# Six attentions in one kernel: the inside of each attention in another order

## The chip, the cores and the metric

The kernel runs on all 8 cores of one Trainium2 chip. Each core works on two of the 16 sequences by itself; nothing is exchanged. The metric is the device time of the slowest core in microseconds. Engines are TensorE (PE; its weight loads are PEld), VectorE (DVE), ScalarE (ACT), GpSimd (POOL) and SyncE (SP).

## What is computed

The reference chains four small transformer blocks over a stream `x` of 16 sequences of 64 tokens and 128 features, with a context of the same shape. There are 16 heads of 8 features, and everything is float32. In short:

```
x = x + attn(ln(x), ln(x), causal, rope) Wo            # sa0
x = x + attn(ln(x), ctx, rope) Wo                      # ca0
x = x + gelu(ln(x) W1) W2                              # ff0
x = x + attn(ln(x), ln(ctx)) Wo                        # ca1
x = x + silu(x W1) W2                                  # ff1
top 10 tokens of x: x = attn(x, ctx) Wo + bo           # ca2
x = x + attn(ln(x), ln(x)) Wo                          # sa3
x = x + attn(ln(x), ln(ctx)) Wo                        # ca3
x = x + two of eight experts(ln(x)), weighted by gates # moe
attn: softmax(q k / sqrt(8)) v, row by row and head by head
```

The 256 by 256 shapes named in the first block are the same 16 x 64 tokens as that block sees them.

## The kernel before, in words

Weights and tables come in by 20 transfers issued at the start; the last lands about 31 us in, and there is no other traffic but the output. The activations stay in SBUF with features on the partitions. Every engine has its own program, written out by hand in one function `build`; engines wait for each other by counting semaphores, and no planner moves anything. An instruction that waits holds up all that stands behind it on its engine.

There are six attentions (`ATTNS`), each of two sequences. PSUM has four banks `ps_s[:, 0:4]` for it: banks 0 and 1 belong to the first sequence, 2 and 3 to the second, one bank for each `STRIP` of eight heads. A bank's first 256 columns hold the scores (a row is a query of one half of the heads, and four slots of 64 keys stand beside each other); the other 256 take the turned scores. The steps are:

- TensorE: `bias_scores` (L854) for some, then `score` (L864), 16 passes of 32x64 tiles. A float32 matmul runs as two passes, so the profile counts two for each.
- VectorE: `shift` (L608) takes the maximum of each row and slot, 128x256 to 128x4 (L615), and subtracts it (L621). Order now: maxima of banks 0 and 1, subtraction of bank 0, maxima of banks 2 and 3, subtractions of 2 and 3.
- ScalarE: `shift` (L438) does bank 1 (`ACT_BANK`) in place of VectorE, by four activations whose bias is the negated maximum (L443).
- TensorE: `attention` (L950) turns each bank by two transposes (L961), in the order 0, 1, 2, 3, with other work for later stages put between them by `between` (L894): folded weights and biases, keys and values of coming attentions (`project_values`, L846).
- ScalarE: `exponentials` (L446) makes `probs_t` of each bank (L451).
- TensorE: for each sequence the denominators (probabilities times ones) and then the values (L970), each in 16 passes on four column tiles of 32.
- VectorE: `normalize` (L636) takes the reciprocal of each sequence's denominators (L645) and multiplies both sequences at once (L653). In ca2 ScalarE inverts the second sequence by logarithm and exponential (L523, L525), and two products mask the tokens that are not chosen (L649).
- TensorE: `join_heads` (L819) multiplies by the output weights, after `open_join` (L813, `centre` times the coming stream) and some `keep_warm` passes (L801), which only occupy TensorE.

VectorE reads the folded weights of later stages out of PSUM by `copy_folds` (L625) behind the shift. GpSimd spreads keys over the slots (`spread_keys`, L337), adds output biases to the stream (L335) and prepares the mask and the sum for ca2 (L384 to L392).

## Time and profile before

| | |
|---|---|
| median of 3 runs (lowest, highest) | 91.27 us (91.23, 94.04) |
| profiled execution | 90.39 us, span 88.2 us on core 1 |
| spans of the other cores | 87.5 to 88.1 us |
| granted TensorE clock | 1.000 of full speed (2.4 GHz) on every core |
| busy: PE, PEld, DVE, ACT, POOL | 89%, 70%, 49%, 54%, 23% of the span |
| chain that ended last | PE 63%, DVE 17%, DMA 7%, ACT 3%, issue 3%, POOL 2% |
| expert stage at the end | from about 69.9 us to the end |

A line of a timeline reads: start in us from the start of the span, busy time in us, engine, line of the kernel, operation, output and inputs, shapes, how many are merged, and in brackets the idle time before and what ended it. A merged line of N instructions is busy from the start of the first to the end of the last; they overlap. TensorE's busy share is not its share of peak.

### The profile page before, as it was taken

What the parts mean: (1) busy time and instruction counts of PE and PEld (TensorE: products, weight loads), DVE (VectorE), ACT (ScalarE), POOL (GpSimd) and SP (SyncE); (2) the same over time, 40 slices, a digit from 0 to 9 for tenths busy, and PEclk for the clock granted to TensorE, in tenths of its full rate; (3) what the DMA queues carried; (4) which work ended last, traced back from release to release, by engine and by line L of the source; (5) the groups of instructions that cost most, each with busy time, mean ns of one, the idle gap of its engine ahead of it and who ended that gap; (6) DMA issues with size and microseconds to landing.
All of it is one profiled execution on the core that took longest, in us unless ns stands there. A gap on an engine that the chain in (4) does not pass through costs nothing.

```text
span 88.2 us, 2485 instructions; the slowest of 8 cores (87.5 to 88.2 us)
## 1 busy us (share of the span) xinstructions
PE 78.4 (89%) x1006; PEld 62.0 (70%) x1006; DVE 43.2 (49%) x148; ACT 47.7 (54%) x145; POOL 19.9 (23%) x39
## 2 busy tenths in 40 slices
PE   6997799788999998989879797999899899999980
PEld 4557568565789983758648573777467699998980
DVE  2014697646673336561397549863765255211220
ACT  0540656431736961796757232913361888885750
POOL 3270635870007037007003920002000000000000
PEclk9999999999999999999999999999999999999999
DMA  0889999999997100000000000000000000000001
GB/s 21 142 237 306 310 261 296 286 313 364 312 357 305 59 7 0 0 7 0 0 0 0 7 0 0 0 7 0 0 0 7 0 0 0 0 0 7 0 0 33
DMA packets 2907, 8.04 MB, mean 91 GB/s; under 512 B 712, under 2 KB 1616, under 8 KB 2640
## 3 DMA queue, kind: packets, MB, share of 16 engines
q1 hardware_dynamic: 2464, 7.66, 28.2%
q10 hardware_dynamic: 432, 0.23, 0.9%
q8 instruction: 8, 0.13, 0.6%
q14 instruction: 3, 0.02, 0.1%
HBM read 7.82 MB, written 0.07 MB: 89 GB/s over the span
## 4 chain that ended last, share of the span: by engine, by line
PE 63%; DVE 17%; DMA 7%; ACT 3%; issue 3%; POOL 2%; SPq 1%; DVEq 0%
PE ps_s L1119 8%; PE ps_s L961 8%; DMA late_sb<-in_late 7%; PE ps_s L970 6%; DVE row_max L615 5%; PE ps_k L1129 4%; PE ps_q L1129 4%; PE ps_s L873 3%; PE ps_k L839 2%; PE ps_s L861 2%; PE ps_x L817 2%; PE ps_x L826 2%; DVE shifted L621 2%; DVE rden L645 2%; PE ps_q L842 2%
## 5 line engine op out<-in xcount | busy, mean ns | idle before, releaser
L552 ACT ACTIVATE hid_e<-ps_s,moe_cols_sb 128x128 f32<-128x128 f32 x32 | 11.4, 367 | 3.0 <-PE ps_s L1119 1.0
L1119 PE MATMUL ps_s<-feat,moe_sb 128*128 128x128 f32 x64 | 12.0, 277 | 0.3 <-DVE feat L601 0.3
L961 PE MATMUL ps_s<-ident,shifted 128*128 128x128 f32 x48 | 9.3, 292 | 2.3 <-DVE shifted L621 2.1
L443 ACT ACTIVATE shifted<-ps_s,row_max 128x64 f32<-128x64 f32 x24 | 5.6, 315 | 9.8 <-DVE row_max L615 9.8
L615 DVE TENSOR_REDUCE row_max<-ps_s 128x4 f32<-128x256 f32 x24 | 9.0, 416 | 3.2 <-PE ps_s L873 3.2
L451 ACT ACTIVATE probs_t<-ps_s 128x256 f32<-128x256 f32 x24 | 8.7, 386 | 3.0 <-PE ps_s L961 3.0
L1119 PEld LDWEIGHTS ps_s<-feat,moe_sb 128*128 128x128 f32 x64 | 9.5, 192 | 0.6 <-DVE feat L601 0.6
L405 ACT ACT_TABLE_LOAD x6 | 7.7, 1283 | 2.2 <-issue 2.1
L645 DVE RECIPROCAL rden<-ps_s 128x64 f32<-128x64 f32 x11 | 6.1, 558 | 4.5 <-PE ps_s L970 4.4
L961 PEld LDWEIGHTS ps_s<-ident,shifted 128*128 128x128 f32 x48 | 5.2, 144 | 4.3 <-DVE shifted L621 3.1
L873 PE MATMUL ps_s<-keys,queries 32*64 32x256 f32 x96 | 6.5, 384 | 1.3 <-DVE queries L606 0.5
L803 PE MATMUL ps_s<-zeros 128*32 128x256 bf16 x37 | 6.4, 328 | 0.9 <-POOL zeros L314 0.9
L621 DVE TENSOR_TENSOR shifted<-ps_s,row_max 128x256 f32<-128x256 f32 x18 | 6.9, 413 | 0.0
L418 ACT ACTIVATE squares<-ps_x 128x128 f32<-128x128 f32 x6 | 1.7, 278 | 9.1 <-PE ps_x L826 8.0
L1129 PE MATMUL ps_q<-moe_sb,hid_e 128*128 128x128 f32 x32 | 6.3, 278 | 0.0
L1129 PE MATMUL ps_k<-moe_sb,hid_e 128*128 128x128 f32 x32 | 5.9, 280 | 0.0
L873 PEld LDWEIGHTS ps_s<-keys,queries 32*64 32x64 f32 x96 | 3.4, 131 | 3.4 <-ACT keys L475 0.8
L335 POOL TENSOR_SCALAR stream_next<-stream,cols_sb 128x128 f32<-128x128 f32 x3 | 1.8, 606 | 16.7 <-DVE stream L577 16.7
L803 PEld LDWEIGHTS ps_s<-zeros 128*32 128x32 bf16 x37 | 3.7, 112 | 2.3 <-POOL zeros L314 0.9
L970 PE MATMUL ps_s<-probs_t,late_sb 128*32 128x64 f32 x192 | 5.2, 225 | 0.0
L970 PE MATMUL ps_s<-probs_t,values 128*32 128x64 f32 x192 | 4.9, 219 | 0.0
L1129 PEld LDWEIGHTS ps_q<-moe_sb,hid_e 128*128 128x128 f32 x32 | 4.9, 192 | 0.0
(214 smaller groups left out, 149.9 us busy)
## 6 DMA issues: line engine op xcount, KB each, us to landing
moe_sb<-in_moe_w SPq DMA_DIRECT2D x2, 2048.0 KB
w_sb<-in_weights SPq DMA_DIRECT2D x4, 320.0 KB, 10.0
mlp_sb<-in_mlp_w SPq DMA_DIRECT2D x2, 512.0 KB, 9.1
w2t_sb<-in_w2t SPq DMA_DIRECT2D x1, 256.0 KB, 6.2
w_sb<-in_weights SPq DMA_DIRECT2D x1, 256.0 KB, 8.6
w_sb<-in_weights SPq DMA_DIRECT2D x1, 192.0 KB, 5.1
late_sb<-in_late SPq DMA_DIRECT2D x1, 152.0 KB, 6.0
w_sb<-in_weights ACTq DMA_DIRECT2D x1, 128.0 KB, 3.0
```

Of the source, the lines that this page charges most:

```text
L405: nc.scalar.preload_act_table_set(name)
L451: nc.scalar.activation(probs_t[:, b], both, ACT.Exp, scale=SCALE).then_inc(probs_ready, 1)
L552: nc.scalar.activation(hid_e[:, e % 2, c, :], ps_s[:, c, 0:P], ACT.Gelu, bias=moe_cols_sb[:, i:i + 1]).then_inc(expert_active, 1)
L615: v.tensor_reduce(row_max[:, b], scores[b % STRIPS], AX_X, ALU.max, negate=(b == ACT_BANK)).then_inc(row_max_ready, 1)
L621: v.tensor_tensor(shifted[:, b].rearrange("p (t k) -> p t k", t=SLOTS), scores[b % STRIPS], most, ALU.subtract).then_inc(shift_done, 1)
L645: v.reciprocal(rden[:, s], ps_s[:, s * STRIPS, 0:SEQ]).then_inc(den_inverted, 1)
L803: mm(bank[0:BLOCK_F, WARM_N:2 * WARM_N], zeros16[:, :].broadcast_to([P, BLOCK_F]), zeros16[:, :].broadcast_to([P, WARM_N]), start=True, st ...
L873: ins = mm(ps_s[h * SEQ:(h + 1) * SEQ, s * STRIPS + g, 0:SLOTS * SEQ], queries[r, s], keys[r, a, s].rearrange("p t k -> p (t k)"), start=n ...
L961: ins = nc.tensor.transpose(ps_s[:, b, at:at + HALVES * SEQ], shifted[:, b, j * BLOCK:(j + 1) * BLOCK], ident[:, :])
L970: ins = mm(ps_s[k * BLOCK_F:(k + 1) * BLOCK_F, s * STRIPS + (what is not None), 0:SEQ], cells[:, h * HALF_F:h * HALF_F + BLOCK_F], probs_t ...
L1119: mm(ps_s[:, c, 0:P], moe1_sb[:, e, c * P:(c + 1) * P], feat[:, :], start=True, stop=True).then_inc(expert_hidden, 1)
L1129: ins = mm(ps_e[e % 2][:, 0:D], hid_e[:, e % 2, c, :], moe2_sb[:, e, c, :], start=(c == 0), stop=(c == CH - 1))
```

## The change

It touches each attention and what stands around it:

- `ACT_BANK` is 0: ScalarE shifts the first bank. Transposes and exponentials go in the order 1, 0, 2, 3 (`ORDER`).
- VectorE takes one maximum for banks 2 and 3 together, 128x512 to 128x8. The subtraction of bank 1 stands behind the first two maxima.
- The sums of ones are made in halves of two blocks, as each bank's exponentials are there: bank 1's half between the transposes of banks 2 and 3. The value products of both sequences follow all of them. Denominators lie in banks 1 and 2, values in 0 and 3.
- From ca0 on, ScalarE inverts the second sequence by logarithm and exponential, VectorE the first by its reciprocal, and the two sequences are multiplied one after the other. In ca2 the mask of the second is multiplied into its values by a separate instruction.
- What `between` put between the transposes of single banks now stands at three places: behind the scores, between the second and third bank, or behind the value products. The values of ca1 come ahead of its keys. In sa0 ScalarE copies the folded weights in place of VectorE, and squares and centres the context ahead of its shift.
- GpSimd adds the two roped halves of ca0's keys in place of VectorE, and spreads these keys ahead of the roped bias.
- `keep_warm` ahead of the joins: ca1 4 to 0 passes, sa3 and ca3 2 to 1.

```
-ACT_BANK = 1
+
+ACT_BANK = 0
+ORDER = (1, 0, 2, 3)
+
+DEN_BANK, O_BANK = (1, 2), (0, 3)
...
-WARM_HEADS = {"sa0": 0, "ca0": 0, "ca1": 4, "ca2": 0, "sa3": 2, "ca3": 2}
+WARM_HEADS = {"sa0": 0, "ca0": 0, "ca1": 0, "ca2": 0, "sa3": 1, "ca3": 1}
...
+                    link(pool.tensor_tensor(rope_k[:, 2], rope_k[:, 0], rope_k[:, 1], ALU.add))
...
+            spread_keys("ca0")
             pool.wait_ge(small_copied, 1)
             pool.wait_ge(early_loaded, 16)
             pool.tensor_scalar(roped_bias[:, 0], table("cos"), small("ca0", "bq"), None, ALU.mult)
             link(pool.tensor_scalar(roped_bias[:, 1], table("sin"), small("ca0", "bqr"), None, ALU.mult))
             pool.tensor_tensor(roped_bias[:, 2], roped_bias[:, 0], roped_bias[:, 1], ALU.add).then_inc(bias_roped, 1)
-            spread_keys("ca0")
...
+            def invert(name):
+
+                a = ATTNS.index(name)
+                act.wait_ge(den_ready, SEQS_CORE * (a + 1))
+                nc.scalar.activation(den_logs[:, :], ps_s[:, DEN_BANK[1], 0:SEQ], ACT.Ln).then_inc(den_logged, 1)
+                act.wait_ge(den_logged, a)
+                nc.scalar.activation(rden[:, 1], den_logs[:, :], ACT.Exp, scale=-1.0).then_inc(act_den_inverted, 1)
...
+            nc.scalar.activation(ctx_squares[:, :], ps_u[:, 0:P], ACT.Square).then_inc(ctx_squared, 1)
+            nc.scalar.copy(ctx_centred[:, :], ps_u[:, 0:P]).then_inc(ctx_centred_copied, 1)
             shift("sa0")
-            nc.scalar.activation(ctx_squares[:, :], ps_u[:, 0:P], ACT.Square).then_inc(ctx_squared, 1)
-            exponentials("sa0", (0,))
-            nc.scalar.copy(ctx_centred[:, :], ps_u[:, 0:P]).then_inc(ctx_centred_copied, 1)
-            exponentials("sa0", (1, 2, 3))
+            exponentials("sa0", ORDER)
+            nc.scalar.copy(folded_sb[:, 0, :], fold_a)
+            nc.scalar.copy(as_halves(folded_sb[:, 1, :]), turned(fold_a)).then_inc(folds_act_copied, 1)
...
+            place_values("ca1", ps_values)
+            exponentials("ca0", ORDER)
             raw_keys("ca1")
-            place_values("ca1", ps_values)
+            invert("ca0")
...
+            exponentials("ca1", ORDER)
+            raw_keys("ca2")
+            invert("ca1")
             load_set("silu_and_others")
-            raw_keys("ca2")
...
+                def subtract_max(b):
+                    dve.wait_ge(row_max_ready, (BANKS - 1) * a + min(b + 1, BANKS - 1))
+                    most = row_max[:, b].rearrange("p (t k) -> p t k", k=1).broadcast_to([P, SLOTS, SEQ])
+                    v.tensor_tensor(shifted[:, b].rearrange("p (t k) -> p t k", t=SLOTS), scores(b), most, ALU.subtract).then_inc(shift_done, 1)
+
+                for b in range(STRIPS):
+                    dve.wait_ge(scores_ready, BANKS * a + b + 1)
+                    v.tensor_reduce(row_max[:, b], scores(b), AX_X, ALU.max, negate=(b == ACT_BANK)).then_inc(row_max_ready, 1)
+                subtract_max(1)
+                if name == "ca2":
+                    choose()
+                dve.wait_ge(scores_ready, BANKS * (a + 1))
+                both = ps_s[:, STRIPS:BANKS, 0:SLOTS * SEQ].rearrange("p b (t k) -> p b t k", t=SLOTS)
+                v.tensor_reduce(row_max[:, STRIPS:BANKS], both, AX_X, ALU.max).then_inc(row_max_ready, 1)
+                subtract_max(2)
+                subtract_max(3)
...
+                def invert(s):
+                    dve.wait_ge(den_ready, SEQS_CORE * a + s + 1)
+                    inverted[0] += 1
+                    v.reciprocal(rden[:, s], ps_s[:, DEN_BANK[s], 0:SEQ]).then_inc(den_inverted, 1)
+
+                invert(0)
+                if name == "sa0":
+
+                    invert(1)
+                    copy_folds(1, (), (1, 3))
+                    dve.wait_ge(den_inverted, inverted[0])
+                    dve.wait_ge(o_ready, SEQS_CORE * (a + 1))
+                    v.tensor_tensor(heads_out[:, :, :], ps_s[:, 0:BANKS:BANKS - 1, 0:SEQ], rden[:, :, :], ALU.mult).then_inc(o_normed, 1)
+                    return
                 dve.wait_ge(den_inverted, inverted[0])
+                if name == "ca2":
+                    dve.wait_ge(chosen_used, 1)
+                    v.tensor_tensor(rden_chosen[:, 0], rden[:, 0], ps_u[:, P:P + SEQ], ALU.mult).then_inc(den_chosen, 1)
+                    dve.wait_ge(den_chosen, 1)
+                dve.wait_ge(o_ready, SEQS_CORE * a + 1)
+                v.tensor_tensor(heads_out[:, 0], ps_s[:, O_BANK[0], 0:SEQ], rden_chosen[:, 0] if name == "ca2" else rden[:, 0], ALU.mult)
                 dve.wait_ge(o_ready, SEQS_CORE * (a + 1))
-                v.tensor_tensor(heads_out[:, :, :], ps_s[:, 1:BANKS:STRIPS, 0:SEQ], by[:, :, :], ALU.mult).then_inc(o_normed, 1)
+                if name == "ca2":
+
+                    v.scalar_tensor_tensor(o_chosen[:, :], not_chosen[:, SEQ:P], 1.0, ps_s[:, O_BANK[1], 0:SEQ], ALU.subtract, ALU.mult).then_inc(o_chosen_made, 1)
+                    dve.wait_ge(o_chosen_made, 1)
+                    dve.wait_ge(act_den_inverted, a)
+                    v.scalar_tensor_tensor(heads_out[:, 1], o_chosen[:, :], -1.0, rden[:, 1], ALU.mult, ALU.mult).then_inc(o_normed, 1)
+                    return
+                dve.wait_ge(act_den_inverted, a)
+                v.tensor_tensor(heads_out[:, 1], ps_s[:, O_BANK[1], 0:SEQ], rden[:, 1], ALU.mult).then_inc(o_normed, 1)
...
-                if name == "sa0" and at == 0:
+                if name == "sa0" and at == "scored":
                     pe.wait_ge(woc_act_copied, 1)
                     pe.wait_ge(small0_copied, 1)
                     fold_gain("ca0", "q", fold_a)
+                    pe.wait_ge(ctx_squared, 1)
+                    pe.wait_ge(ctx_centred_copied, 1)
+                    mm(ps_u[:, 2 * P:3 * P], mean_of[:, :], ctx_squares[:, :], start=True, stop=True).then_inc(ctx_variance_ready, 1)
                     fold_bias("ca0", "bq", 0)
-                if name == "sa0" and at == 1:
+                if name == "sa0" and at == "half turned":
+                    pe.wait_ge(w_loaded["ca0"], 16)
                     pe.wait_ge(ca0_turned, 2)
-                    fold_bias("ca0", "bqr", 1)
-                    pe.wait_ge(w_loaded["ca0"], 16)
-                    fold_bias("ca0", "bo", 2).then_inc(folds_made, 1)
-                if name == "sa0" and at == 2:
                     mm(ps_k[:, P:2 * P], weight("ca0", "k"), ctx_sb[:, :], start=True, stop=True)
                     mm(ps_k[:, 2 * P:3 * P], turned_weight("ca0", "k"), ctx_sb[:, :], start=True, stop=True).then_inc(k_projected, 1)
-                if name == "sa0" and at == 3:
-                    pe.wait_ge(ctx_centred_copied, 1)
-                    pe.wait_ge(ctx_squared, 1)
-                    mm(ps_u[:, 2 * P:3 * P], mean_of[:, :], ctx_squares[:, :], start=True, stop=True).then_inc(ctx_variance_ready, 1)
+                if name == "sa0" and at == "last":
+                    pe.wait_ge(folds_act_copied, 1)
+                    fold_bias("ca0", "bqr", 1)
+                    fold_bias("ca0", "bo", 2).then_inc(folds_made, 1)
                     project_values("ca0", ctx_sb, ps_q[:, 3 * P:4 * P])
-                if name == "ca0" and at == 0:
+                if name == "ca0" and at == "scored":
                     fold_output("ca0", fold_b)
+                    pe.wait_ge(w_loaded["ca1"], 16)
+                    pe.wait_ge(ctx1_ready, 1)
+                    project_values("ca1", ctx1_feat, ps_values)
+                if name == "ca0" and at == "half turned":
                     fold_bias("ca1", "bq", 0).then_inc(folds_made, 1)
-                if name == "ca0" and at == 1:
-                    pe.wait_ge(ctx1_ready, 1)
+                    pe.wait_ge(values_ready, VALUED.index("ca1") + 1)
                     mm(ps_keys, weight("ca1", "k"), ctx1_feat[:, :], start=True, stop=True).then_inc(k_projected, 1)
-                if name == "ca0" and at == 2:
-                    project_values("ca1", ctx1_feat, ps_values)
-                if name == "ca1" and at == 0:
+                if name == "ca1" and at == "scored":
                     pe.wait_ge(w_loaded["ca2"], 16)
                     fold_bias("ca2", "bo", 0).then_inc(folds_made, 1)
-                if name == "ca1" and at == 1:
+                if name == "ca1" and at == "half turned":
                     mm(ps_keys, weight("ca2", "k"), ctx_sb[:, :], start=True, stop=True).then_inc(k_projected, 1)
-                if name == "ca1" and at == 2:
+                if name == "ca1" and at == "last":
+                    pe.wait_ge(keys_raw_ready, CROSS.index("ca2") + 1)
                     project_values("ca2", ctx_sb, ps_values)
-                if name == "ca2" and at == 0:
+                if name == "ca2" and at == "scored":
                     pe.wait_ge(tokens_copied, 1)
                     fold_output("ca2", fold_b)
-                if name == "ca2" and at == 1:
                     fold_bias("sa3", "bq", 0)
                     fold_bias("sa3", "bk", 1)
+                if name == "ca2" and at == "half turned":
+                    fold_bias("sa3", "bo", 2).then_inc(folds_made, 1)
                     pe.wait_ge(diag_made, 1)
                     mm(ps_u[:, P:2 * P], mean_of[:, :], chosen_diag[:, :], start=True, stop=True).then_inc(chosen_spread, 1)
-                if name == "ca2" and at == 2:
-                    fold_bias("sa3", "bo", 2).then_inc(folds_made, 1)
-                if name == "sa3" and at == 0:
+                if name == "sa3" and at == "scored":
                     pe.wait_ge(feat_ready, 3)
                     project_values("sa3", feat, ps_values)
-                if name == "sa3" and at == 1:
                     fold_output("sa3", fold_b)
-                if name == "sa3" and at == 2:
+                if name == "sa3" and at == "half turned":
                     fold_bias("ca3", "bq", 0)
                     fold_bias("ca3", "bo", 1).then_inc(folds_made, 1)
-                if name == "ca3" and at == 0:
+                if name == "ca3" and at == "scored":
                     fold_output("ca3", fold_b).then_inc(folds_made, 1)
...
+            def weigh(name, what, s, blocks):
+
+                bank = DEN_BANK[s] if what is None else O_BANK[s]
+                for h in range(HALVES):
+                    for k in blocks:
+                        cells = table("ones") if what is None else values[:, ATTNS.index(name), s * BLOCKS + k].rearrange("p t f -> p (t f)")
+                        ins = mm(ps_s[k * BLOCK_F:(k + 1) * BLOCK_F, bank, 0:SEQ], cells[:, h * HALF_F:h * HALF_F + BLOCK_F],
+                                 probs_t[:, s * STRIPS + k // PAIRS, k % PAIRS, h * SEQ:(h + 1) * SEQ], start=(h == 0), stop=(h == HALVES - 1))
+                return ins
 
             def attention(name):
                 a = ATTNS.index(name)
                 score(name)
-                for b in range(BANKS):
-                    between(name, b)
+                between(name, "scored")
+                for n, b in enumerate(ORDER):
+                    if n == 2:
+                        between(name, "half turned")
                     if b == ACT_BANK:
                         pe.wait_ge(act_shift_done, a + 1)
                     else:
-                        pe.wait_ge(shift_done, (BANKS - 1) * a + b + (b < ACT_BANK))
+                        pe.wait_ge(shift_done, (BANKS - 1) * a + b)
                     for j in range(PAIRS):
                         at = SLOTS * SEQ + j * BLOCK
                         ins = nc.tensor.transpose(ps_s[:, b, at:at + HALVES * SEQ], shifted[:, b, j * BLOCK:(j + 1) * BLOCK], ident[:, :])
                     ins.then_inc(scores_turned, 1)
+                    if n == 2:
+                        if name == "sa0":
+                            pe.wait_ge(late_loaded, 16)
+                        pe.wait_ge(probs_ready, BANKS * a + 1)
+                        weigh(name, None, 0, (2, 3))
+                pe.wait_ge(probs_ready, BANKS * a + 2)
+                weigh(name, None, 0, (0, 1)).then_inc(den_ready, 1)
+                pe.wait_ge(probs_ready, BANKS * a + 3)
+                weigh(name, None, 1, (0, 1))
+                pe.wait_ge(probs_ready, BANKS * a + 4)
+                weigh(name, None, 1, (2, 3)).then_inc(den_ready, 1)
                 pe.wait_ge(values_ready, VALUED.index(name) + 1)
                 for s in range(SEQS_CORE):
-                    pe.wait_ge(probs_ready, BANKS * a + (s + 1) * STRIPS)
-                    for what, done in ((None, den_ready), (values, o_ready)):
-                        for h in range(HALVES):
-                            for k in range(BLOCKS):
-                                cells = table("ones") if what is None else values[:, a, s * BLOCKS + k].rearrange("p t f -> p (t f)")
-                                ins = mm(ps_s[k * BLOCK_F:(k + 1) * BLOCK_F, s * STRIPS + (what is not None), 0:SEQ],
-                                         cells[:, h * HALF_F:h * HALF_F + BLOCK_F],
-                                         probs_t[:, s * STRIPS + k // PAIRS, k % PAIRS, h * SEQ:(h + 1) * SEQ], start=(h == 0), stop=(h == HALVES - 1))
-                        ins.then_inc(done, 1)
+                    weigh(name, values, s, range(BLOCKS)).then_inc(o_ready, 1)
+                between(name, "last")
```

## Rows read from the trace of the kernel before

**Rows 1.** VectorE timeline (start us, duration us, engine, line, operation): maxima of five attentions.

```profile
11.12 0.75 DVE L615 TENSOR_REDUCE row_max<-ps_s 128x4 f32<-128x256 f32 x2 [0.83 <-PE ps_s L873]
...
20.83 0.76 DVE L615 TENSOR_REDUCE row_max<-ps_s 128x4 f32<-128x256 f32 x2 [0.75 <-PE ps_s L873]
...
46.06 0.75 DVE L615 TENSOR_REDUCE row_max<-ps_s 128x4 f32<-128x256 f32 x2
...
54.15 0.75 DVE L615 TENSOR_REDUCE row_max<-ps_s 128x4 f32<-128x256 f32 x2
...
62.37 0.75 DVE L615 TENSOR_REDUCE row_max<-ps_s 128x4 f32<-128x256 f32 x2 [0.83 <-PE ps_s L873]
```

**Rows 2.** TensorE timeline: the join after sa0, ca0, ca2, sa3, ca3.

```profile
16.96 0.46 PE L824 MATMUL ps_u<-heads_out,w_sb 128*128 128x128 f32 x2 [0.46 <-DVE heads_out L653]
...
25.97 0.49 PE L826 MATMUL ps_x<-heads_out,woc_sb 128*128 128x128 f32 x2
...
50.27 0.49 PE L826 MATMUL ps_x<-heads_out,woc_sb 128*128 128x128 f32 x2
...
59.15 0.49 PE L826 MATMUL ps_x<-heads_out,woc_sb 128*128 128x128 f32 x2
...
67.18 0.49 PE L826 MATMUL ps_x<-heads_out,woc_sb 128*128 128x128 f32 x2
```

**Rows 3.** VectorE timeline inside ca3.

```profile
64.04 0.74 DVE L621 TENSOR_TENSOR shifted<-ps_s,row_max 128x256 f32<-128x256 f32 x2
...
65.70 1.10 DVE L645 RECIPROCAL rden<-ps_s 128x64 f32<-128x64 f32 x2 [0.72 <-PE ps_s L970]
...
66.84 0.29 DVE L653 TENSOR_TENSOR heads_out<-ps_s,rden 128x128 f32<-128x128 f32 x1
```

**Rows 4.** ScalarE timeline inside ca3.

```profile
63.16 0.93 ACT L443 ACTIVATE shifted<-ps_s,row_max 128x64 f32<-128x64 f32 x4 [2.01 <-DVE row_max L615]
...
64.61 1.08 ACT L451 ACTIVATE probs_t<-ps_s 128x256 f32<-128x256 f32 x3 [0.25 <-PE ps_s L961]
```

**Rows 5.** VectorE timeline: the copy of a whole bank.

```profile
28.66 0.68 DVE L712 COPY w2c_sb<-ps_q 128x512 f32<-128x512 f32 x1
```

**Rows 6.** TensorE timeline inside ca0.

```profile
22.60 0.44 PE L961 MATMUL ps_s<-ident,shifted 128*128 128x128 f32 x2
...
22.96 0.45 PE L851 MATMUL ps_k<-w_sb,ctx_feat 128*64 128x64 f32 x8
...
23.35 0.66 PE L961 MATMUL ps_s<-ident,shifted 128*128 128x128 f32 x4
...
23.93 0.43 PE L970 MATMUL ps_s<-probs_t,late_sb 128*32 128x64 f32 x16
...
25.12 0.49 PE L817 MATMUL ps_x<-stream_next,centre 128*128 128x128 f32 x2
...
25.44 0.51 PE L810 MATMUL ps_k<-cols_sb,mlp_sb 128*128 128x1 f32 x4
```

**Rows 7.** TensorE timeline: the end of ca3.

```profile
65.75 0.43 PE L970 MATMUL ps_s<-probs_t,late_sb 128*32 128x64 f32 x16
...
65.99 0.41 PE L970 MATMUL ps_s<-probs_t,values 128*32 128x64 f32 x16
...
66.33 0.49 PE L817 MATMUL ps_x<-stream_next,centre 128*128 128x128 f32 x2
...
66.75 0.40 PE L803 MATMUL ps_q<-zeros 128*32 128x256 bf16 x2
```

**Rows 8.** ScalarE timeline: the inversion in ca2.

```profile
49.07 0.22 ACT L523 ACTIVATE den_logs<-ps_s 128x64 f32<-128x64 f32 x1 [0.55 <-PE ps_s L970]
...
49.33 0.26 ACT L525 ACTIVATE rden<-den_logs 128x64 f32<-128x64 f32 x1
```

**Rows 9.** GpSimd timeline ahead of ca0.

```profile
14.09 0.45 POOL L360 TENSOR_SCALAR roped_bias<-early_sb,small_sb 128x64 f32<-128x64 f32 x1 [2.25 <-DVE small_sb L632]
...
15.43 1.04 POOL L344 TENSOR_TENSOR keys<-rope_k,early_sb 128x512 f32<-128x512 f32 x1
```

More of the change, by code:

```diff
@@ L164, in build @@
         heads_out = sb("heads_out", [P, SEQS_CORE, SEQ])
+        o_chosen = sb("o_chosen", [P, SEQ])
         token_sb = sb("token_sb", [P, SEQ])
@@ L491, in _ @@
             shift("ca0")
-            exponentials("ca0", range(BANKS))
+            place_values("ca1", ps_values)
+            exponentials("ca0", ORDER)
             raw_keys("ca1")
-            place_values("ca1", ps_values)
+            invert("ca0")
             square(3)
@@ L504, in _ @@
             shift("ca1")
-            exponentials("ca1", range(BANKS))
+            exponentials("ca1", ORDER)
+            raw_keys("ca2")
+            invert("ca1")
             load_set("silu_and_others")
-            raw_keys("ca2")
             place_values("ca2", ps_values)
@@ L531, in _ @@
             shift("sa3")
-            exponentials("sa3", (0,))
             place_values("sa3", ps_values)
-            exponentials("sa3", (1, 2, 3))
+            exponentials("sa3", ORDER)
+            invert("sa3")
             square(6)
@@ L538, in _ @@
             shift("ca3")
-            exponentials("ca3", range(BANKS))
+            exponentials("ca3", ORDER)
+            invert("ca3")
             square(7)
@@ L609, in shift, with scores @@
                 a = ATTNS.index(name)
[L610 to L623 removed]
+                def scores(b):
+                    return ps_s[:, b, 0:SLOTS * SEQ].rearrange("p (t k) -> p t k", t=SLOTS)
+                def subtract_max(b):
[13 more added lines that the diff above has]
+                subtract_max(3)
             def copy_folds(count, folds, smalls):
@@ L692, in _ @@
             dve.wait_ge(keys_pool_spread, 1)
-            rope_biased("ca0", "k", ps_k[:, P:3 * P], rope_k, rope_k[:, 2]).then_inc(keys_roped, 1)
+            v.scalar_tensor_tensor(rope_k[:, 0], by_seq(ps_k[:, P:2 * P]), col("ca0", "bk"), angles("cos"), ALU.add, ALU.mult)
+            v.scalar_tensor_tensor(rope_k[:, 1], by_seq(ps_k[:, 2 * P:3 * P]), col("ca0", "bkr"), angles("sin"), ALU.add, ALU.mult).then_inc(keys_roped, 1)
             normalize("sa0")
```

45 lines of the change are left out of this document (7 added, 38 removed).

## The prediction, made before the change was run

> **What bounds the kernel now.** I read the chain of waits first: it runs through TensorE for 63% of the span, VectorE 17%, and changes engine every fraction of a microsecond. So no engine is the bound; what counts is how long each attention takes from its first maximum (call it R) to its join. The timelines give R for sa0, ca0, sa3 and ca3 as 11.12, 20.83, 54.15 and 62.37 [rows 1], and the joins as 16.96, 25.97, 59.15 and 67.18 [rows 2]: 5.84, 5.14, 5.00 and 4.81 us. ca1 repeats ca0. ca2 joins at 50.27, its second pair of maxima at 46.06 (R + 1.26 there, since `choose` sits ahead of it).
>
> In ca3 there is almost nothing beside the attention, so it shows the bare chain. Two maxima take 0.75 [rows 1]; the last two subtractions end at 64.04 + 0.74 = 64.78, R + 2.41 [rows 3]. ScalarE has bank 1 shifted by 63.16 + 0.93 = 64.09 [rows 4], earlier than VectorE has the last bank: VectorE sets the pace. The three exponentials from 64.61 end at 65.69, the last having begun at 65.31, 0.53 after its subtraction (the transposes are between). Then the denominators of the second sequence at 65.75 [rows 7], the two reciprocals to 66.80, the product at 66.84 to 67.13 [rows 3], the join at 67.18: 1.49 us from the last exponential.
>
> **VectorE's part of the shift.** Today no subtraction stands right behind its own maximum. In the new order the one of bank 1 does, and so does that of bank 2 behind the joined maximum. A consumer starts 0.04 after its producer's end (66.80 to 66.84 [rows 3]), where independent instructions overlap and follow each 0.33 (two maxima in 0.75, the fifth instruction of ca3 at R + 1.67 [rows 1, 3]). So: both maxima to R + 0.75, subtraction at 0.79 to 1.20, joined maximum from 1.12. It reads 512 elements per partition; the trace has no such reduction. Two at the present pitch are 0.67, the copy of 512 elements took 0.68 [rows 5], two unoverlapped maxima would be 0.83. I take 0.68, the same element count: it ends at 1.80; the subtractions end at 2.25 (bank 2) and 2.58 (bank 3), 0.17 later than now. The joining saves nothing, the two exposed waits cost.
>
> **ScalarE's part.** Starting on bank 0 it begins 0.33 us earlier, but this wait wasn't last. Price 0. The `place_values` copies moved between its shift and its exponentials end before bank 2 is turned; `raw_keys` falls into the wait for the denominators.
>
> **TensorE's new order.** After the transposes of bank 2 come the sums of ones over bank 1's probabilities, and only then the transposes of bank 3. Both borders change the tile from 128x128 to 128x32 and back. ca0 shows the price: two transposes at 22.60, next group with smaller tiles at 22.96, 0.36 later; four transposes at 23.35, next at 23.93, 0.58 later [rows 6]. So a pair is 0.22 and the change 0.14. The half group itself has 8 passes in place of 16, but on two of the four column tiles, each still with four passes one after the other. Nearest row: the 8 passes of `project_values`, on two column tiles, hold TensorE 0.39 until the next transposes (22.96 to 23.35) [rows 6]; the 16 passes on four tiles 0.34 (65.99 to 66.33) [rows 7], change of tile included in both. I take 0.34 for the half group; the low end is 0.22, if 8 passes are half of 16. Bank 2 is ready at 2.25, transposes from 2.31, ones from 2.67, bank 3's transposes from 3.01 (they could have gone at 2.64), done 0.44 later, exponential at 3.49 to R + 3.87. In ca3 it ends at R + 3.32 today.
>
> The Trainium skill, TensorEngine Tiling (Array Packing), Key Properties, says that changing the tiling mode drains TensorE, while tiles of one mode run in parallel. It speaks against this order, and the 0.14 us above is what this trace has for it. With the drains left out, the sum below would be about 6 x 0.28 = 1.7 us lower, no change.
>
> **The tail.** Denominators of the last half from 3.92, 0.43 busy [rows 6], logarithm at 4.40, 0.22, gap 0.04, exponential 0.26 [rows 8], visible 4.97; product of 64 elements 0.23 (from 0.29 for 128 [rows 3] and 0.41 for 256, which is 0.74 less the pitch of 0.33), join at R + 5.25 with a hand-off of 0.05. This is 1.38 from the last exponential against 1.49: a gain of 0.11. But the value products now all stand behind the denominators, where the first half ran ahead before. TensorE: groups 0.24 apart (65.75 to 65.99), so the last value group at 4.41, `open_join` 0.34 later at 4.75, warm pass 0.42 later at 5.17 (66.33 to 66.75) [rows 7], a change of tile: 5.33. In ca0, `fold_hidden_bias` comes 0.32 behind `open_join` (25.12 to 25.44) and has four passes of 0.11: 5.51 [rows 6].
>
> **The sum**, against the present intervals: ca3 5.33 - 4.81 = +0.52; sa3 5.33 - 5.00 = +0.33; ca0 5.51 - 5.14 = +0.37; ca1 5.25 less about 5.15 = +0.10 (no `open_join`; `project_values` fits into the 0.5 us left, and the table load behind the inversion ends as the hidden layer is ready). ca2: joined maximum at 46.06 + 0.12, last exponential 2.75 later at 48.93, value products done at 49.89; then one more multiplication than elsewhere: two of 0.23 with gaps, join at 50.49, +0.22. sa0: last exponential 14.99, last value group 15.53, then behind it what was between the transposes: 0.34, four passes 0.44, tile change 0.14, `project_values` 0.39, `open_join` 0.32, join at 17.16, +0.20. In sa0 the last exponential comes 0.4 earlier than today; the work only moved behind it. Total +1.74 us.
>
> On GpSimd the keys of ca0 come first and the roped bias after `small_sb`, near 16.7: three products and sums took 14.09 to 15.43 [rows 9], so it ends at 18.1. The first maximum of ca0 would be at 21.0 and its scoring groups take under 2.2 us: hidden, by some 0.7 us. The extra sum on GpSimd is hidden likewise. No DMA is moved. The removed warm passes (four, one, one) stood in waits: 0.
>
> The profiled execution took 90.39, so 92.1; it stood 0.88 below the median of 91.27. By the median: **93.0**. Bounds: half groups at the low end (0.12 on the path twice, six times) -1.4; joined maximum at 0.83, +0.9. Its own range is 92.4 to 93.7.
>
> **Rivals.**
> - *Half groups cost half.* 0.11 less before bank 3 and in the tail, six times 0.22: +0.4, 91.7. For it: 8 passes in place of 16. Against: the pace of `project_values`.
> - *The order pays (the other side).* If TensorE fits the ones into the wait for bank 3, its transposes go at R + 2.64, the last exponential ends at 3.47 and the join comes at 4.8. Then sa0 -0.66 (join 16.30), ca0 and ca1 -0.35 each, sa3 -0.2, ca3 and ca2 0 (ca2's `open_join` waits for GpSimd, whose work starts with the same small copy): -1.6, 89.7. It decides from 0.3 us saved per attention against my chain. Against it are both tile borders [rows 6, 7].
> - *Joined maximum slow.* At 0.83: 93.9; it passes 2% from about 0.70.
> - *Clock.* It was 1.000 throughout, ca0 and ca2 without warm passes; fewer in ca1, sa3, ca3 could let it fall. No row has the lower level; a whole attention of 5 us, 63% TensorE, at 1.2 in place of 2.4 GHz would add 3: 96.
>
> **Chances.** My chain 0.48, of it 0.20 above 2%; half groups 0.15; the order pays 0.15, half of it beyond 2% (below 89.4); joined maximum 0.14, nearly all slower; clock 0.04; no rival named, near no change, 0.04. 2% (1.8 us) is about what a measurement tells from no change. Faster 0.08, within 0.56, slower 0.36. The range 90.7 to 93.9 leaves out most of the paying order, the clock and the upper half of the slow maximum.
>
> **What would show it.** After: last exponential at R + 3.87; a gap of about 0.7 us between the starts of bank 2's and bank 3's transposes; joined maximum of 0.68; joins at R + 5.25 to 5.5. A last exponential at R + 3.5 in ca3 proves the paying order; a half group that holds TensorE 0.22 or less proves the first rival. I am wrong if the two tile changes overlap the wait for bank 3.

## The result, and the profile after

The changed kernel takes 93.22 us (median of 4 runs, 92.42 to 93.68), the kernel before 91.38 us beside it (91.23 to 94.04). The ratio is 1.0199, 95% interval 1.011 to 1.029: slower by about 2%. Beside the experiments it took 1.0201 of before (1.014 to 1.026). Both intervals reach to either side of 2%: it is slower, but whether by more than 2% is not settled. The ratios leave out executions that the chip ran in its slower state, as the one of 94.04 us. The profiled execution took 92.42 us against 90.39 before.

The page of the changed kernel: the span, the busy time of TensorE, the granted clock in 40 slices, and the shares of the chain that ended last.

```profile
span 90.3 us, 2476 instructions; the slowest of 8 cores (89.5 to 90.3 us)
...
PE 81.9 (91%) x1000; PEld 65.0 (72%) x1000; DVE 42.1 (47%) x140; ACT 50.8 (56%) x155; POOL 20.3 (22%) x40
...
PEclk9999999999999999999999999999999999999999
...
PE 70%; DVE 21%; ACT 4%; issue 3%; POOL 0%; DVEq 0%; POOLq 0%
```

The granted clock is at its upper level throughout (0.998 to 1.000 of full speed as the mean of a core), so the "Clock" rival is out. On the chain TensorE rose from 63% to 70% and VectorE from 17% to 21%; the 7% of DMA that the chain of before had is not in this one.

The same stretch as in [rows 3, 4, 7], ca3 on core 5 of the changed kernel:

```profile
63.92 0.76 DVE L635 TENSOR_REDUCE row_max<-ps_s 128x4 f32<-128x256 f32 x2 [0.83 <-PE ps_s L909]
...
64.71 0.42 DVE L631 TENSOR_TENSOR shifted<-ps_s,row_max 128x256 f32<-128x256 f32 x1
65.05 0.68 DVE L641 TENSOR_REDUCE row_max<-ps_s 128x8 f32<-128x512 f32 x1
...
65.77 0.76 DVE L631 TENSOR_TENSOR shifted<-ps_s,row_max 128x256 f32<-128x256 f32 x2
66.24 0.44 PE L1009 MATMUL ps_s<-ident,shifted 128*128 128x128 f32 x2 [0.40 <-DVE shifted L631]
...
66.61 0.42 PE L992 MATMUL ps_s<-probs_t,late_sb 128*32 128x64 f32 x8
...
66.96 0.44 PE L1009 MATMUL ps_s<-ident,shifted 128*128 128x128 f32 x2
67.33 0.79 PE L992 MATMUL ps_s<-probs_t,late_sb 128*32 128x64 f32 x18
67.44 0.38 ACT L457 ACTIVATE probs_t<-ps_s 128x256 f32<-128x256 f32 x1 [0.33 <-PE ps_s L1009]
...
68.95 0.23 DVE L689 TENSOR_TENSOR heads_out<-ps_s,rden 128x64 f32<-128x64 f32 x1
69.08 0.28 PE L839 MATMUL ps_q<-zeros 128*32 128x256 bf16 x1
69.30 0.38 PE L862 MATMUL ps_x<-heads_out,woc_sb 128*128 128x128 f32 x1
```

R is 63.92. The joined maximum takes 0.68 us. The subtraction of bank 3 ends at 66.53, but its transposes start only at 66.96: from bank 2's at 66.24 they stand 0.72 apart, 0.37 to the ones passes and 0.35 through them. The last exponential ends at 67.82, R + 3.90, and the join starts at 69.30, R + 5.38; before it was R + 4.81 [rows 1, 2].

All kernels below are compared by three things read from the traces of all 8 cores, medians over the cores: the interval from the first maximum to the join of each attention, the sum of the six, and the end of the last exponential of ca3. For ca2, sa3 and ca3 the interval runs to the second product of the join, which starts 0.33 us behind the first in every kernel, but for ca2 in e6, e8 and e11, where it is 0.22 to 0.24. So only differences count, and for ca2 those three stand about 0.1 better here than to the first product.

The columns sa0 to last exp. are in us; the last one is the time against before's.

| kernel | sa0 | ca0 | ca1 | ca2 | sa3 | ca3 | sum | last exp. ca3 | ratio (95%) |
|---|---|---|---|---|---|---|---|---|---|
| before | 5.85 | 5.14 | 5.15 | 5.80 | 5.33 | 5.14 | 32.41 | 3.32 | 1 |
| changed (e12) | 5.99 | 5.44 | 5.40 | 6.40 | 5.70 | 5.71 | 34.63 | 3.90 | 1.0201 (1.014, 1.026) |
| e1 whole sums | 5.62 | 5.07 | 5.05 | 6.40 | 5.32 | 5.33 | 32.79 | 3.51 | 1.0032 (0.998, 1.008) |
| e2 half behind | 5.61 | 5.05 | 5.02 | 6.40 | 5.31 | 5.32 | 32.70 | 3.51 | 1.0028 (0.998, 1.008) |
| e3 separate maxima | 6.02 | 5.47 | 5.21 | 6.21 | 5.68 | 5.51 | 34.10 | 3.71 | 1.0201 (1.012, 1.028) |
| e4 keys earlier | 5.99 | 5.44 | 5.40 | 5.98 | 5.70 | 5.70 | 34.21 | 3.90 | 1.0165 (1.009, 1.024) |
| e5 before, half between | 6.39 | 5.59 | 5.59 | 6.19 | 5.77 | 5.52 | 35.04 | 3.71 | 1.0291 (1.021, 1.038) |
| e6 all four edits | 5.37 | 4.94 | 4.86 | 5.52 | 5.20 | 5.09 | 30.99 | 3.33 | 0.9892 (0.985, 0.994) |
| e7 warm passes back | 5.99 | 5.44 | 5.67 | 6.39 | 5.81 | 5.81 | 35.12 | 3.90 | 1.0242 (1.018, 1.031) |
| e8 whole sums, keys earlier | 5.62 | 5.07 | 5.05 | 5.63 | 5.33 | 5.33 | 32.02 | 3.51 | 0.9964 (0.992, 1.001) |
| e9 middle group of 16 | 6.00 | 5.45 | 5.42 | 6.40 | 5.71 | 5.72 | 34.70 | 3.91 | 1.0268 (1.020, 1.034) |
| e10 middle group of 4 | 5.98 | 5.43 | 5.40 | 6.40 | 5.69 | 5.70 | 34.60 | 3.89 | 1.0161 (1.010, 1.022) |
| e11 e6, sums first | 5.59 | 5.04 | 4.86 | 5.52 | 5.25 | 5.14 | 31.41 | 3.32 | 0.9943 (0.991, 0.998) |

The changed kernel's intervals are 2.22 us longer in sum: +0.14, +0.30, +0.25, +0.60, +0.37, +0.57. Between the attentions nothing moved but 0.07 us less from sa0 to ca0. The loss is in the attentions, in every one of them, and largest in ca2.

### The profile page after: what moved, and what is told of

It reads as the page before. It is cut to its first block, busy times and chain, and to the rows that moved or that the text cites. A ratio compares the mean times of both kernels' runs of the same rounds, so it can differ in the third digit from the quotient of the medians.

```text
span 90.3 us, 2476 instructions; the slowest of 8 cores (89.5 to 90.3 us)
## 1 busy us (share of the span) xinstructions
PE 81.9 (91%) x1000; PEld 65.0 (72%) x1000; DVE 42.1 (47%) x140; ACT 50.8 (56%) x155; POOL 20.3 (22%) x40
## 4 chain that ended last, share of the span: by engine, by line
PE 70%; DVE 21%; ACT 4%; issue 3%; POOL 0%; DVEq 0%; POOLq 0%
PE ps_s L992 10%; PE ps_s L1171 8%; PE ps_s L1009 7%; DVE row_max L635 5%; DVE shifted L631 5%; PE ps_k L1181 4%; PE ps_q L1181 4%; PE ps_s L839 4%; PE ps_k L875 3%; DVE row_max L641 3%; PE ps_s L909 3%; PE ps_k L870 2%; PE ps_s L897 2%; PE ps_x L853 2%; PE ps_q L878 2%
## 5 line engine op out<-in xcount | busy, mean ns | idle before, releaser
L992 PE MATMUL ps_s<-probs_t,late_sb 128*32 128x64 f32 x192 | 8.3, 224 | 0.0
L992 PEld LDWEIGHTS ps_s<-probs_t,late_sb 128*32 128x32 f32 x192 | 5.9, 109 | 2.4 <-ACT probs_t L457 1.3
L662 DVE RECIPROCAL rden<-ps_s 128x64 f32<-128x64 f32 x7 | 3.9, 558 | 6.1 <-PE ps_s L992 6.1
L635 DVE TENSOR_REDUCE row_max<-ps_s 128x4 f32<-128x256 f32 x12 | 4.5, 419 | 3.2 <-PE ps_s L909 3.2
L418 ACT ACTIVATE logs<-ps_k 128x128 f32<-128x128 f32 x7 | 1.9, 277 | 5.4 <-PE ps_k L875 5.4
```

The lines of the kernel that those rows point to most:

```text
L635: v.tensor_reduce(row_max[:, b], scores(b), AX_X, ALU.max, negate=(b == ACT_BANK)).then_inc(row_max_ready, 1)
L992: ins = mm(ps_s[k * BLOCK_F:(k + 1) * BLOCK_F, bank, 0:SEQ], cells[:, h * HALF_F:h * HALF_F + BLOCK_F], probs_t[:, s * STRIPS + k // PAIRS ...
```

## The experiments

The theory: the half group of ones that runs ahead of bank 3's transposes holds TensorE as long as a whole one and makes the last exponential late. The rivals: the place costs nothing and VectorE's new order is the cause, or passes cost by their number. ca2 has a second cause, of its own.

### Where the half group stands: e1, e2, e5

e1 has whole groups behind all transposes:

```diff
-                    if n == 2:
-                        ...
-                        weigh(name, None, 0, (2, 3))
...
-                weigh(name, None, 0, (0, 1)).then_inc(den_ready, 1)
-                pe.wait_ge(probs_ready, BANKS * a + 3)
-                weigh(name, None, 1, (0, 1))
+                weigh(name, None, 0, range(BLOCKS)).then_inc(den_ready, 1)
...
-                weigh(name, None, 1, (2, 3)).then_inc(den_ready, 1)
+                weigh(name, None, 1, range(BLOCKS)).then_inc(den_ready, 1)
```

> The changed kernel with its denominators as whole groups of 16 ones passes, the first behind all four transposes; joined maxima and ScalarE's two new tasks stay. Theory (the half group ahead of bank 3's transposes holds TensorE 0.35 us and so delays the last exponential): the last exponential ends about 3.5 us behind the first maximum instead of 3.90, and sa0, ca0, ca1, sa3 and ca3 each get about 0.4 us shorter, ca2 not (its heads_out is held for another reason); together about -2.0 us against the changed kernel, near 91.2 us by its fast time of about 93.2. Rival (the place of the half group costs nothing, and what is lost is VectorE's longer queue): about -0.3 us, last exponential still near 3.9.

The last exponential ends at 3.51 to 3.52 us outside ca2, the five intervals are 0.35 to 0.38 shorter, ca2 is the same to 0.01: -1.84 us in sum, in the ratio -1.7 points (1.5 us). The rival, that the place of the half group costs nothing, is out. What VectorE's order costs beside it is in e3.

e2 keeps the halves and moves the first one only out of the loop, behind the last transposes (`if n == 2:` and its indent are gone).

> The changed kernel with the half groups kept, only the first of them placed behind the transposes of bank 3. Theory (placing): the last exponential ends at 3.5 us behind the first maximum as with whole groups, but four half groups in a row queue on TensorE, so that the second sequence's sum is done only some 0.2 us earlier than in the changed kernel: about -0.2 us in each of five attentions, -1.0 us together. If halving itself cost nothing, it would come out as the kernel with whole groups, -2.0 us. Rival (neither placing nor halving matters): 0.

It comes out as e1 (sum 32.70 against 32.79). So the halving costs nothing, contrary to the second half of my theory, and the placing is all. ca3 on core 3 of this kernel:

```profile
65.31 0.75 DVE L631 TENSOR_TENSOR shifted<-ps_s,row_max 128x256 f32<-128x256 f32 x2
...
65.79 0.77 PE L1009 MATMUL ps_s<-ident,shifted 128*128 128x128 f32 x4 [0.40 <-DVE shifted L631]
...
66.26 0.71 ACT L457 ACTIVATE probs_t<-ps_s 128x256 f32<-128x256 f32 x2 [0.40 <-PE ps_s L1009]
```

The joined maximum is still there; all four transposes of banks 2 and 3 take 0.77 together, and the last two exponentials follow each other without a gap.

e5 does the one part alone, in the kernel before:

```diff
                     if b == 2:
+                        ...
+                        pe.wait_ge(probs_ready, BANKS * a + 1)
+                        weigh_ones(0, (0, 1))
...
+                        if what is None and s == 0:
+                            weigh_ones(0, (2, 3)).then_inc(done, 1)
+                            continue
```

> The kernel before with one part of the change: in every attention the first sequence's ones passes of bank 0 (8 of 16) run on TensorE between the transposes of bank 2 and bank 3, the other 8 as before behind all transposes. Maxima, shifts and inversions stay as they were. Theory (placing costs what the half group and its tile changes take, where bank 3's subtraction is already there): the last exponential ends 0.35 to 0.5 us later in every attention, together +2.0 to +2.6 us, ratio about 1.025, although nothing else is changed. Rival (it costs only in company of the joined maximum, or the half group falls in idle time of TensorE): 0 to +0.5 us.

It costs +2.63 us in the intervals and 2.9% in time. That is more than the whole change, which has gains beside its losses: in sa0 the last exponential ends at R + 4.27 before, 4.81 in e5, and 3.90 in the changed kernel. In ca3 the price is the same in both kernels: the last exponential ends 0.39 later in e5 than before (3.71 against 3.32), and 0.39 later in the changed kernel than in e1 (3.90 against 3.51). Core 5, ca3:

```profile
66.08 0.80 PE L969 MATMUL ps_s<-ident,shifted 128*128 128x128 f32 x4 [0.19 <-ACT shifted L443]
...
66.81 0.42 PE L957 MATMUL ps_s<-probs_t,late_sb 128*32 128x64 f32 x8
...
67.16 0.44 PE L969 MATMUL ps_s<-ident,shifted 128*128 128x128 f32 x2
...
67.64 0.38 ACT L451 ACTIVATE probs_t<-ps_s 128x256 f32<-128x256 f32 x1 [0.33 <-PE ps_s L969]
```

The same 0.35 us from the ones passes to bank 3's transposes. Bank 3's subtraction ends at 66.73 and the last exponential begins at 67.64, 0.91 behind it; in [rows 3, 4] it followed by 0.53.

### How long the group takes: e9, e10

e9 puts 16 passes there (bank 1's probabilities into all four column tiles), e10 only 4. Both edits in one view, with remarks that the code does not have:

```diff
-                        weigh(name, None, 0, (2, 3))
+                        weigh_twice(0)                 # e9
+                        weigh(name, None, 0, (3,))     # e10, and (0, 1, 2) behind
```

> The changed kernel with 16 ones passes in place of 8 between the transposes of bank 2 and 3: bank 1's probabilities are summed a second time into the other two column tiles, and those sums are overwritten by the real ones later. Theory (a group costs by the passes that follow one another on one column tile, four in both cases, so the half group costs as much as a whole one): last exponential still 3.90 us behind the first maximum, every interval as in the changed kernel, ratio within 0.3% of its own. Rival (the cost goes by the number of passes): the group takes up to 0.35 us more, the last exponential at up to 4.25, up to +2.0 us in all.

> The changed kernel with 4 ones passes (one block, one column tile) between the transposes of bank 2 and 3, and the other 12 of the first sequence's sum behind bank 3's. Theory (four passes on one tile follow one another): last exponential still near 3.90 us behind the first maximum, ratio as of the changed kernel. Rival (by the number of passes): the group takes about half the time, the last exponential at 3.75 or so, about -0.9 us in all.

e9, ca3 on core 0:

```profile
65.87 0.44 PE L1015 MATMUL ps_s<-ident,shifted 128*128 128x128 f32 x2 [0.40 <-DVE shifted L631]
66.24 0.43 PE L989 MATMUL ps_s<-probs_t,late_sb 128*32 128x64 f32 x16
66.60 0.44 PE L1015 MATMUL ps_s<-ident,shifted 128*128 128x128 f32 x2
```

e10, ca3 on core 3:

```profile
65.79 0.44 PE L1009 MATMUL ps_s<-ident,shifted 128*128 128x128 f32 x2 [0.40 <-DVE shifted L631]
66.15 0.41 PE L992 MATMUL ps_s<-probs_t,late_sb 128*32 128x64 f32 x4
66.50 0.44 PE L1009 MATMUL ps_s<-ident,shifted 128*128 128x128 f32 x2
```

From the ones to bank 3's transposes it is 0.36 us with 16 passes, 0.35 with 8, 0.35 with 4; the last exponential ends at 3.91, 3.90, 3.89. The price does not go by the number of passes. The ratios, 1.0268 and 1.0161, stand 0.7% above and 0.4% below the changed kernel's, more than the 0.3% expected, where the sums of the intervals differ by 0.07 and 0.03 us. The confidence interval of the changed kernel overlaps both others, so no price by the number of passes follows from the times; the difference that the times show has no cause in the intervals and stays open. All three groups have four passes per column tile, so these runs can't tell "four in a row on a tile" from a fixed price of a small group between two changes of tile.

### VectorE's order: e3

```diff
-                for b in range(STRIPS):
+                def take_max(b):
...
+                take_max(0)
+                take_max(1)
+                take_max(2)
...
-                v.tensor_reduce(row_max[:, STRIPS:BANKS], both, AX_X, ALU.max).then_inc(row_max_ready, 1)
+                take_max(3)
```

> The changed kernel with four separate row maxima (0, 1, 2, subtraction of bank 1, 3, subtractions of 2 and 3) in place of two and a joined one. Theory (the joined maximum of 0.68 us makes bank 2's subtraction wait for both banks): bank 2's and 3's subtractions end about 0.17 us earlier, -0.17 us in each of five attentions, -0.85 us together, with the 0.72 us between the transposes of bank 2 and 3 unchanged. Rival (two of 0.4 us and one of 0.68 us are the same work, and TensorE's half group hides it): 0; a second rival, the third single maximum delays bank 1's subtraction: +0.1 each, +0.5 us.

By the traces ca1, ca2 and ca3 are 0.19 to 0.20 us shorter, sa3 0.02, sa0 and ca0 0.03 longer (in ca0 bank 2's transposes follow TensorE's other work and do not wait for their subtraction, and the third maximum makes all of it start later, with bank 1's transposes): -0.53 us against -0.85 expected. So VectorE's order is a second, smaller cause. The time stayed the same all the same. The stretch from the second product of ca3's join to the end, 20.64 us in the changed kernel (median of the cores), is 21.17 here, which is the 0.53 that the intervals gained. Up to the last `mix` nothing differs (18.67 us in both), but the write of `out` takes longer. DMA issues, last column from issue to landing, slowest core of the changed kernel (e12) and of e3, which read, in this order:

```profile
out<-mix SPq DMA_DIRECT2D x1, 64.0 KB, 1.6
```

```profile
out<-mix SPq DMA_DIRECT2D x1, 64.0 KB, 2.0
```

It is so on all eight cores of e3, e6 and e11 (1.96 to 2.32 us) and on none of the others: 1.53 to 1.71 in the kernel before, which has separate maxima too, in the changed one and in the rest. The cause is open.

### ca2: e4

```diff
             pool.wait_ge(tokens_chosen, 1)
             pool.tensor_scalar(chosen_diag[:, :], ...)
+            spread_keys("ca3")
...
             pool.tensor_tensor(stream_next[:, :], kept[:, :], chosen_bias[:, :], ALU.add).then_inc(next_ready, 1)
-            spread_keys("ca3")
```

Before the run, the changed kernel, core 5, ca2, VectorE and GpSimd:

```profile
50.28 1.04 POOL L350 TENSOR_TENSOR keys<-keys_raw,early_sb 128x512 f32<-128x512 f32 x1
...
50.49 0.22 DVE L683 SCALAR_TENSOR_TENSOR o_chosen<-not_chosen,ps_s 128x64 f32<-128x64 f32 x1
50.74 0.65 DVE L686 SCALAR_TENSOR_TENSOR heads_out<-o_chosen,rden 128x64 f32<-128x64 f32 x1
...
51.45 0.49 PE L862 MATMUL ps_x<-heads_out,woc_sb 128*128 128x128 f32 x2 [0.53 <-DVE heads_out L686]
```

L683 and L686 are the same form and size, 0.22 and 0.65 us. L683 has one input in PSUM (`ps_s`), L686 has both in SBUF. L683 ran wholly beside GpSimd's sum too, and took its 0.22. GpSimd's sum ends at 51.32, L686 at 51.39.

> The changed kernel with GpSimd's spreading of the last attention's keys moved ahead, so that it does not run beside the heads_out of ca2. Theory (the 0.65 us that VectorE's 128x64 scalar_tensor_tensor takes there is the wait for GpSimd's tensor_tensor on the shared reads): it takes about 0.22 us, ca2's interval falls from 6.40 to about 6.0 us, -0.4 us of the whole. Rival (the form of the operation itself is that slow with its operands there): it still takes 0.65 us and the time stays the same within 0.1 us.

L686 takes 0.22 us on all eight cores, and the interval of ca2 fell by 0.42:

```profile
50.70 0.22 DVE L686 SCALAR_TENSOR_TENSOR heads_out<-o_chosen,rden 128x64 f32<-128x64 f32 x1
50.98 0.49 PE L862 MATMUL ps_x<-heads_out,woc_sb 128*128 128x128 f32 x2
```

e1 gave the counterpart. With the exponentials 0.38 earlier L686 starts earlier relative to GpSimd and simply takes longer, so that ca2 gains nothing (core 5):

```profile
48.43 1.04 POOL L350 TENSOR_TENSOR keys<-keys_raw,early_sb 128x512 f32<-128x512 f32 x1
48.55 1.00 DVE L686 SCALAR_TENSOR_TENSOR heads_out<-o_chosen,rden 128x64 f32<-128x64 f32 x1
```

It ends 0.08 behind GpSimd's 49.47, as it did by 0.07 above. In the kernel before, the same GpSimd instruction ran beside VectorE's product too, but that one reads PSUM and one tile of SBUF, and takes its usual 0.29 (core 5):

```profile
49.37 1.04 POOL L344 TENSOR_TENSOR keys<-keys_raw,early_sb 128x512 f32<-128x512 f32 x1
...
49.62 0.29 DVE L653 TENSOR_TENSOR heads_out<-ps_s,rden_chosen 128x128 f32<-128x128 f32 x1
```

The Trainium skill, SBUF — State Buffer, section Who interferes with whom, states it: a VectorE instruction with two SBUF inputs contends with a GpSimd instruction that reads SBUF, over a port that is an exclusive lock, and the order of issue decides which of them is blocked. The traces agree, with 0.65, 1.00 and 0.22 us for one instruction.

### The warm passes: e7

```diff
-WARM_HEADS = {"sa0": 0, "ca0": 0, "ca1": 0, "ca2": 0, "sa3": 1, "ca3": 1}
+WARM_HEADS = {"sa0": 0, "ca0": 0, "ca1": 4, "ca2": 0, "sa3": 2, "ca3": 2}
```

> The changed kernel with the numbers of warm passes ahead of the joins as before (ca1 4 in place of 0, sa3 and ca3 2 in place of 1). Theory (ca1's join starts 0.14 us behind the second heads_out because nothing of TensorE ran just before, 0.06 before the change): ca1 0.08 us shorter, sa3 and ca3 0 to +0.1 longer each; the whole within 0.2 us of the changed kernel, ratio about 1.02. Rival (the passes taken out had paid the change some gain): ratio 1.023 or more.

I was wrong on ca1: it is 0.27 us longer, sa3 and ca3 0.11 each. ca1 on core 5 of e7:

```profile
39.98 0.23 DVE L689 TENSOR_TENSOR heads_out<-ps_s,rden 128x64 f32<-128x64 f32 x1
...
40.08 0.62 PE L839 MATMUL ps_q<-zeros 128*32 128x256 bf16 x4
...
40.62 0.49 PE L864 MATMUL ps_u<-heads_out,w_sb 128*128 128x128 f32 x2
```

`heads_out` is ready at 40.21, the join waits for the warm passes until 40.62. Taking them out spares the changed kernel 0.49 us in sum; the ratios, 1.0242 and 1.0201, overlap in their intervals. In the kernel before, the four passes of ca1 ended at 38.59 and `heads_out` at 38.89 (core 5): they stood in a wait. Here the values passes and `project_values` stand ahead of them and they come too late for it.

### The parts put together: e8, e6, e11

e8 is e1 with e4. e6 adds e3's separate maxima and the first sequence's values ahead of the second's ones; e11 is e6 without that last step:

```diff
                 weigh(name, None, 0, range(BLOCKS)).then_inc(den_ready, 1)
+                pe.wait_ge(values_ready, VALUED.index(name) + 1)
+                weigh(name, values, 0, range(BLOCKS)).then_inc(o_ready, 1)
...
                 weigh(name, None, 1, range(BLOCKS)).then_inc(den_ready, 1)
+                weigh(name, values, 1, range(BLOCKS)).then_inc(o_ready, 1)
```

> The changed kernel with whole groups of ones behind all transposes and GpSimd's spreading of the last attention's keys moved ahead; joined maxima, ScalarE's shift of the first bank and its inversion stay. Theory (both causes add up: 2.0 us of the half group, 0.8 us of the wait of VectorE for GpSimd's reads in ca2, where the whole groups alone brought the join forward by nothing): ca2's interval 6.40 to about 5.6 us, the heads_out there 0.22 us in place of 1.00, the sum of the six intervals about 0.4 us below before's: ratio 0.993 to 0.997. Rival (the wait moves on to another of GpSimd's instructions, or bo's copies are late): ca2 stays at 6.0 or more, ratio 1.000 or more.

> The changed kernel with whole groups of ones behind all transposes, separate maxima (0, 1, 2, subtraction of bank 1, 3, subtractions of 2 and 3), the first sequence's 32 values passes ahead of the second's ones, and GpSimd's spreading of the last attention's keys moved ahead. Theory: against whole groups alone (1.0032 of before) ca2 gives 0.8 us (its heads_out was held for 0.78 us), the separate maxima 0 to 0.2 in the late attentions, the order of the values 0: about -0.8 to -1.2 us, ratio 0.990 to 0.994. Rival (the third maximum ahead of bank 1's subtraction starts the whole chain later): ca0, ca1 and sa0 0.1 to 0.3 longer each, ratio about 1.000.

> The fastest version so far (ratio 0.9892) with both sums of ones ahead of all values passes again, that is whole groups, separate maxima and GpSimd's keys earlier. Theory (separate maxima are what made the last exponential earlier, the order of the values only shortens what is behind it): last exponential as in that version (3.33 in ca3), the stretch from it to the join 0.05 to 0.2 longer, ratio 0.991 to 0.996. Rival (the order of the values is all of it): as the version with joined maxima, 0.9964.

> The changed kernel itself once more, beside the other three on one chip, for the levels that the single edits are read against: ratio 1.015 to 1.025; last exponential 3.90 us and joins 5.99, 5.44, 5.40, 6.40, 5.70, 5.70 us behind the first maxima (medians over the cores).

In e8 ca2 falls to 5.63, 0.77 less than in e1 (0.68 to the join's first product), and the sum is 0.39 us below before's; its interval in time still touches 1. In e11 the separate maxima bring the last exponential of ca3 to 3.32 and the sum another 0.61 down. The order of the values in e6 gives 0.42 more, half of it in sa0; the ratio of e6 came out just better than the 0.990 to 0.994 expected. **e6 beats both kernels**: 0.9892 of before (0.985 to 0.994), a gain clear of no change but under 2%, and 3% below the changed one. The intervals say -1.42 us against before, the ratio -1.0; the slower write of `out` (0.64 us in the stretch behind ca3's join) and 0.07 us less between sa0 and ca0 account for most of the difference. With the half group, the joined maximum and GpSimd's wait gone (e11), what is left of the change gains 1.00 us in the intervals.

## Why the prediction came out as it did

- **The likeliest case happened**: the main chain, 93.0 forecast, 93.22 measured, inside its own range of 92.4 to 93.7. The sum over the attentions was +1.74, the trace has +2.22. That the forecast came so close is in part luck: the attentions cost 0.48 more than it had, 0.38 of it in ca2, while the two timed medians stand only 1.84 apart.
- **VectorE** (0.68 for the joined maximum; bank 2's and 3's subtractions 0.17 later): 0.68 measured, bank 3's subtraction ends at R + 2.61 against 2.58. e3 and e11 bear it out: 0.19 us in ca3 for the joined maximum and the order around it. The rival of the slow maximum is out.
- **The half group** (0.34, the price of a whole one; 0.7 between the transposes; last exponential R + 3.87): 0.35, 0.72, R + 3.90. e9 and e10 bear out the bound that I chose; "half groups cost half" is out: even 4 passes don't come near its 0.22.
- **"The order pays"** is refuted on its own ground: e1 and e2 have bank 3's transposes right behind bank 2's, and the last exponential at 3.51, as that rival had it (3.47) for the half group in place. The half group doesn't fit into the wait for bank 3. The Trainium skill's rule that the prediction set against this order, that a change of the tiling mode drains TensorE (the Trainium skill, TensorEngine Tiling (Array Packing), Key Properties), fits the 0.35 us that hardly depend on the passes; no run separates the drain from the passes themselves.
- **sa0, ca0, sa3, ca3**: forecast +0.20, +0.37, +0.33, +0.52; measured +0.14, +0.30, +0.37, +0.57.
- **ca2, the step that failed**: +0.22 forecast, +0.60 measured. The term "two of 0.23 with gaps" for the second sequence's product in ca2 was mis-sized: the second of the two took 0.65. I costed a VectorE operation by its form and size and did not look at what GpSimd does beside it, nor at where its inputs lie. e4 shows the cause: without GpSimd's sum beside it ca2 stands at +0.18. The last exponential of ca2 was forecast at R + 4.13 and came at 4.16.
- **ca1**: +0.10 forecast, +0.25 measured, the join at R + 5.40 against 5.25. Of it 0.03 is the exponential, and the hand-off from `heads_out` (ready at 39.68 on core 5) to the join (39.82) took 0.14 in place of 0.05. From the last exponential to the join it is 1.50 us, 1.49 before: the gain of 0.11 that the tail was to bring did not come. Why the hand-off is longer is open; e7, meant to show it, put the warm passes in the way instead.
- **The removed warm passes, "0"**: in the kernel before ca1's stood in a wait, though no run took them out there. On the new chain they would have cost 0.49 us (e7), so taking them out was needed.

## What to carry to other kernels

A group of small-tile passes pushed between two full-tile operations costs its whole turn on the engine, here 0.35 us for 4 passes as for 16; put it there only if the second operation's input is later than that, and else join the groups at one place. When an operation is split or moved, ask of each new piece where its inputs lie and which GpSimd instruction runs beside it: a VectorE piece with two SBUF inputs can wait for all of it. An instruction that takes longer the earlier it starts, and ends at the same distance behind another engine's, is waiting and not working.

## What was unexpected of the hardware

- The 128x64 operation with both inputs in SBUF took 0.22 us alone. Beside GpSimd's 1.04 us sum it took 0.56 (e3), 0.65 or 1.00 us (e1) and ended 0.08 behind that sum, on every core of every kernel that had the two side by side.
- 4, 8 and 16 passes of ones between transposes hold TensorE 0.35, 0.35 and 0.36 us.
- On single cores TensorE stood still once around ca0 for about half a microsecond, put down to issue. In the profiled execution of the changed kernel it was core 5, which made ca0's interval 5.95 there against the median of 5.44; in e9 it was core 6 (6.09). What it is stays open. Core 5 of the changed kernel:

```profile
21.11 0.27 PE L887 MATMUL ps_k<-w_sb,ctx_feat 128*64 128x64 f32 x1
21.86 0.45 PE L887 MATMUL ps_k<-w_sb,ctx_feat 128*64 128x64 f32 x7 [0.48 <-issue]
```

- The write of `out`, 64 KB, took 1.5 to 1.7 us in some kernels and 2.0 to 2.3 in three others whose code differs elsewhere, the same on all eight cores.
